# Attention products of two ticks made one behind the other in every second tick

**Profile.** One profiled execution on the slowest core, in us unless ns is written; L12 is line 12 of the kernel. 1 busy time (PEld: TensorE's weight loads), 2 busy tenths in 40 slices (PEclk: granted clock), 3 DMA queues, 4 the chain that ended last, 5 costly groups with the idle time before them and its releaser, 6 DMA issues.

```text
span 744.8 us, 12848 instructions
## 1 busy us (share of the span) xinstructions
PE 677.5 (91%) x4168; PEld 286.5 (38%) x4168; DVE 516.8 (69%) x1416; ACT 470.4 (63%) x994; POOL 297.0 (40%) x663
## 2 busy tenths in 40 slices
PE   5399898999999999999999999999999999999943
PEld 3134354454443422434334334343343443433322
DVE  3466586877889889877877876876786777784111
ACT  3134756667575686685785776677678567667611
POOL 5232317326152161182362453435417315235263
PEclk9656999999999999999999999999999999999967
DMA  2761271735427336332415525315244231140000
GB/s 78 184 203 34 69 213 48 230 89 183 129 59 237 80 99 189 108 113 83 141 39 156 147 60 161 111 36 182 74 110 153 65 95 33 34 131 3 33 21 14
DMA packets 81769, 78.73 MB, mean 106 GB/s; under 512 B 6564, under 2 KB 78372, under 8 KB 81704
## 3 DMA queue, kind: packets, MB, share of 16 engines
q1 hardware_dynamic: 81704, 77.93, 36.2%
HBM read 44.81 MB, written 32.52 MB: 104 GB/s over the span
## 4 chain that ended last, share of the span: by engine, by line
PE 78%; ACT 6%; DVE 5%; POOL 4%; issue 4%; DMA 2%; SPq 1%; POOLq 0%; DVEq 0%; ACTq 0%
PE pv_ps L940 21%; PE shared L897 18%; PE st_ps L914 18%; PE shared L980 7%; PE shared L991 4%; PE shared L984 3%; ACT probs L774 3%; PE shared L974 2%; PE shared L968 2%; PE st_ps L917 1%; DMA k_scratch<-k_parts 1%; DVE neg_max L1135 1%; ACT att_u L785 1%; DVE masked L1132 1%; POOL x_n L650 1%
## 5 line engine op out<-in xcount | busy, mean ns | idle before, releaser
L774 ACT ACTIVATE probs<-st_ps 128x512 f32<-128x512 f32 (+3 forms) x768 | 373.2, 546 | 151.4 <-PE st_ps L914 99.9
L1135 DVE TENSOR_REDUCE neg_max<-shared 128x1 f32<-128x512 f32 x512 | 327.8, 683 | 77.6 <-PE shared L897 73.1
L914 PE MATMUL st_ps<-qstk,kstk 75*128 75x512 bf16 (+3 forms) x768 | 261.2, 358 | 12.4 <-ACT probs L774 11.3
L897 PE MATMUL shared<-kstk,qstk 72*128 72x512 bf16 (+3 forms) x768 | 249.0, 365 | 10.0 <-DVE neg_max L1132 3.8
L940 PE MATMUL pv_ps<-probs,vpad 128*32 128x512 f32 (+3 forms) x1536 | 186.2, 557 | 0.7 <-ACT probs L774 0.7
L1132 DVE CUSTOM_DVE_ANT_0 masked<-shared,mask_q 128x128 bf16<-128x128 f32 (+3 forms) x256 | 113.5, 487 | 51.4 <-PE shared L897 50.4
L897 PEld LDWEIGHTS shared<-kstk,qstk 72*128 72x128 bf16 x768 | 73.9, 99 | 176.8 <-DVE neg_max L1135 70.9
L914 PEld LDWEIGHTS st_ps<-qstk,kstk 75*128 75x128 bf16 x768 | 75.2, 99 | 84.4 <-ACT probs L774 34.7
L627 POOL CAST max_parts<-neg_max 128x16 bf16<-128x16 f32 x48 | 9.5, 198 | 148.2 <-DVE neg_max L1135 85.0
L638 POOL TENSOR_SCALAR var_e<-mv 128x4 f32<-128x4 f32 x24 | 5.5, 228 | 133.5 <-DVE mv L1077 133.3
L917 PE MATMUL st_ps<-mask_k,id_b 128*128 128x128 bf16 x256 | 56.5, 226 | 0.0
(11 more groups left out here) (143 smaller groups left out, 628.6 us busy)
## 6 DMA issues: line engine op xcount, KB each, us to landing
qstk<-q_scratch SPq DMA_DIRECT2D x48, 288.0 KB
kstk<-k_scratch SPq DMA_DIRECT2D x48, 288.0 KB
q_scratch<-q_parts SPq DMA_DIRECT2D x33, 384.0 KB, 3.4
k_scratch<-k_parts SPq DMA_DIRECT2D x33, 384.0 KB, 4.4
w_post<-in_w_exp SPq DMA_DIRECT2D x8, 579.5 KB, 4.9
rows_post<-in_rows_exp SPq DMA_DIRECT2D x8, 384.0 KB, 3.4
w_in<-in_w_exp SPq DMA_DIRECT2D x8, 193.0 KB, 3.7
q_scratch<-q_parts SPq DMA_DIRECT2D x6, 192.0 KB, 4.4
```

Source lines behind the costliest of these rows:

```text
L774: nc.scalar.activation(probs[:, tick % PBUF, slot, lo:S], st_ps[:, (NJ * tick + slot) % RING, lo:S], ACT.Exp, scale=SCALE).then_inc(exp_do ...
L897: nc.tensor.matmul(dst[:, 0:keys], qstk[0:KROWS, h, t * P:(t + 1) * P], kstk[0:KROWS, h, 0:keys], start=True, stop=True).then_inc(s_full, 1)
L914: ins = nc.tensor.matmul(st_ps[:, i % RING, lo:S], kstk[0:KALL, h, key * P:(key + 1) * P], qstk[0:KALL, h, lo:S], start=True, stop=(b.step ...
L1135: ins = v.tensor_reduce(found, scores, AX.X, ALU.max, negate=True)
```

**Starting point.**

- median of three runs: 745.14 us
- the profiled execution: 747.24 us, span 744.8 us
- PE (TensorE matmul) busy: 677.5 us, 91%
- DVE (VectorE) busy: 516.8 us, 69%
- ACT (ScalarE) busy: 470.4 us, 63%
- POOL (GpSimd) busy: 297.0 us, 40%
- L940, the attention products: busy, share of the chain that ended last: 186.2 us, 21%
- L914 / L897, transposed / plain scores: share of that chain: 18% / 18%

**Task.**

```python
scores = jnp.einsum('bhqd,bhkd->bhqk', q, k) / scale
scores = jnp.where(causal, scores, -jnp.inf)      # kind A only
probs = jax.nn.softmax(scores, axis=-1)
att = jnp.einsum('bhqk,bhkd->bhqd', probs, v)
...
gate_weights = jax.nn.softmax(gate_logits, axis=-1)
expert_outs = jax.vmap(_encoder_layer, ...)(x, in_proj_w, ...)   # attention, then 128 -> 512 -> 128
return jnp.einsum('be,ebsd->bsd', gate_weights * mask, expert_outs)
```

**Modification.** In an odd tick no attention product is made. In an even tick the products of the two ticks before it are made, one directly behind the other, at the place where one stood. The waits of each product stay what they were.

```diff
             def attention_product(b, tick):
 
-                if (tick == 0 and not b.post) or (tick > 0 and not b.steps):
+                if tick % 2 or (tick == 0 and not b.post) or (tick > 0 and not b.steps):
                     return
-                unit, s, knd = (b.u - 1, TICKS - 1, b.post) if tick == 0 else (b.u, tick - 1, b.steps)
+                unit, knd = (b.u - 1, b.post) if tick == 0 else (b.u, b.steps)
+                for s in (TICKS - 2, TICKS - 1) if tick == 0 else (tick - 2, tick - 1):
+                    product_of(unit, s, knd)
+
+            def product_of(unit, s, knd):
+
                 g, key = s // T, s % T
                 pe.wait_ge(exp_done, unit * NJ * TICKS + NJ * (s + 1))
```

**After the run.** Slower: a run takes 0.9% more time than it did.

The changed kernel takes 752.2 us (median of 18 runs, 746.74 to 755.72), the kernel before 745.11 us (18 runs, 741.35 to 756.62): a ratio of 1.009, 95% interval 1.0065 to 1.0116. It is slower by about 7 us.

The account below looks back on a forecast made before the run. The prediction took TensorE to bound the kernel. Pairing would save about 22 us at most, less about 10 us for new waits, giving 733 us, between 721 and 748, with a 0.7 chance of being faster.

Parts of the forecast that it names:

- What bounds the kernel: Mid-run, TensorE is busy 49.38 of every 50 us; VectorE and ScalarE, at some 37 us each, wait for its scores.
- The saving of a pair: Joining two attention products saves one entry (0.09 us) and one drain (0.14 us): 0.23 us a pair, about 22 us at most.
- What the waits take back: New waits for exponentials and maxima, mainly early and at ticks 0 and 8, take off about 10 of the 22 us.
- the way to a slower kernel: Each pair starves ScalarE and VectorE; TensorE waits 0.3 us a pair, saving only 0.09: about 765 us; slower had chance 0.16.
- The likeliest balance: During a pair of about 1.9 us, buffers hold 1.8 us (ScalarE) and at most 2.7 us (VectorE) of work; some waits appear.

**Why the prediction was wrong.**

The forecast was 733 us (721 to 748), faster with a chance of 0.7. Measured were 752.2 us, against 745.11 us before. The kernel has four causal units of attention and then eight full ones, each of 16 ticks; in a tick TensorE makes four score tiles for ScalarE's exponentials and four for VectorE's maxima.

The main cause: the pairs take up to 22 us out of TensorE's own sequence (96 pairs at the measured 0.23 us), and TensorE then waits as much or slightly more for ScalarE and VectorE. With the exponentials and the maxima halved in width, so that these two engines have time to spare, pairing brings 14 us (737.62 to 723.67 us); with their full work it brings none, and costs 7 us. Most of these 7 us go with TensorE's clock, which falls to half more often in the middle of the run.

- **What bounds the kernel: half right.** TensorE was called the bound, with VectorE and ScalarE some 37 of 50 us busy and able to keep up. That is true on average of the order that stood there. It failed as a statement about the reserve. ScalarE is fed from a ring of three score tiles, VectorE from four banks, and even with single products the kernel is faster when their work is halved: 737.62 us, a ratio of 0.9853 to the kernel before (0.9769 to 0.9937). That they could keep up because a product of 1.00 us stood in every tick is the reading of the lines; no run tested it alone.

- **The saving of a pair: right.** 0.23 us was predicted from an entry of 0.09 and a drain of 0.14 us. Two joined products take 1.86 us to the next start instead of 2 x 1.00, and one entry less. (The forecast made 0.86 us of four streams of 0.22 us, which is 0.88 us.) In the trace the second half of a product's eight matmuls starts 0.43 us behind the first, so two halves make 0.86 us of the 1.00 us, and only the change of kind at both ends costs. The Trainium skill, TensorEngine Tiling (Array Packing), section "Key Properties", states that changing the tiling mode drains TensorE, while different tiles work in parallel. The trace agrees: 0.14 us stand behind the last half, once in a pair instead of twice.

- **What the waits take back: the step that failed.** About 10 us of the 22 were taken off for new waits; they are some 22 to 24 us in all: the savings, and the up to 2.4 us by which the kernel is slower at an equal clock (see the clock, further on). In a full unit the eight pairs save 1.8 us, and the unit takes 60.16 instead of 59.96 us, so 2.0 us of new waits came in. In one such unit (355.1 to 415.3 us) TensorE's starts that come later than the same sequence usually needs add up to 3.2 us, where they added up to 1.2 us before. The new waits are small and stand at many places: for VectorE to free a bank ahead of the transposes of tick 3 (0.39 us), for exponentials in tick 8 (0.36 us), for a hidden layer's eviction in tick 9 (0.47 us), for a residual sum in tick 13 (0.28 us). The mechanism is of the kind that was named as the way to a slower kernel: during the pair ScalarE stands dry (2.22 us at one place, 1.26 us before). Its price was put at 0.3 us a pair, and it is 2.0 / 8 = 0.25 us; but it was set against a saving of 0.09 us, and it met one of 0.23.

- **The likeliest balance was got by the wrong comparison.** The buffers were compared with the length of the pair (1.8 and 2.7 us of work against 1.9 us) and found nearly enough. The 4.7 us that the eight pairs of scores behind it were to take follow from no row: sixteen products at 0.22 us make 3.5 us, and 60.16 us a unit with eight pairs of 1.86 us leave 5.7 us between two pairs, other products included. The places of the waits point to the odd tick behind the pair (ticks 3, 9 and 13 above): the scores then come with no attention product between them, and the other products between the slots, which need a bank or an eviction from the same two engines, no longer have a product of 1.00 us to hide behind. No run with another order or with more buffers tested this, nor which of the two engines matters more.

- **The clock: left out.** The forecast did not consider it. At a mean clock of 0.958 the changed kernel's three runs took 747.1 to 747.4 us and five runs of the kernel before 744.5 to 745.2 us, 2.4 us less. Between 0.947 and 0.952 there is no difference: twelve runs of the changed kernel have a median of 752.3 us, seven of the kernel before 752.4 us. So waits and savings nearly cancel at an equal clock, and the rest of the 7 us, about 5 us or more, goes with the mean clock, which was 0.952 or less in 14 of 18 runs of the changed kernel and in 8 of 38 of the kernel before. This split is worked out from the runs and not from an experiment of its own. In the profiled run the clock halved for 13.7 us just as the first full unit began, after TensorE was busy 4.33 of 5 us and then 1.95 of 2.85 us, and for three shorter stretches later. With twelve idle-filling score products in front of that place, the half-clock stretch was gone and the kernel took 748.44 us. The Trainium skill, TensorE: Matmul & The Clock Gate, section "A second HAM failure mode: psum-queue depth-cycling", tells of frequent short idle times between groups of matmuls that make the clock go back and forth. The trace agrees with that in kind: no single wait in the 8 us ahead of that fall was longer than 0.81 us.

What stays open is why the fall is more frequent with pairs. The wait at the passage from the last causal to the first full unit is there in the kernel before too (3.56 of 5 us busy at 235 to 240 us, at full clock). With only the four pairs nearest to it TensorE was idle as much as in the changed kernel, the clock held in the profiled run, and the kernel took 744.7 us. And with these four made single again in the changed kernel the clock still fell there and the kernel took 752.41 us. With pairs in the full units alone the kernel took 749.24 us, with four of ten runs at 0.952 or less; so the pairs of the earlier causal units may have a part in it, which was not shown.

**What to carry to other kernels.**

A long block on the bounding engine can also be the time in which its partners catch up; before it is moved or joined with another, ask what will stand between two of their hand-overs afterwards, and compare the partners' backlog over the stretch without it, not only over the block. A saving in the engine's own sequence is to be tested with the partners' work lightened: if it shows there and not in the whole kernel, look next at the hand-overs between the engines (whether larger buffers would have kept the saving was not tested here). And where the clock fell in this kernel, many waits of a few tenths of a microsecond cost more than their sum: 1.6 us of idle time stood before a first full unit that took 7.6 us longer.

**What was not expected of the hardware.**

The clock of TensorE halved in the middle of a run after TensorE had been busy 4.33 of 5 us and then 1.95 of 2.85 us, and stayed at half for 13.7 us although TensorE was then busy without a break. In other runs of the same kernel the mean clock was higher: the same program took 746.74 to 755.72 us, with a mean clock of 0.940 to 0.958.
